# Casts of the input between the casts of weight tile 1, and half a cell in place of useless products

## What was changed

- TensorE: the 17 products of `keep_warm` are gone. The first input half (k 0 to 3) of cell (0, 1) is computed in two parts of 256 tokens, one ahead of `turn_weight(0, 1)`, one ahead of the second half of cell (0, 0). The two halves of tile 2's low-rank product stand around `subtract_wh(0, 1)`. Six slices of cell (0, 2) instead of four come before `turn_weight(1, 0)`.
- ScalarE: it fills tile 1 with the lowest code, which GpSimd did. `x_hi(4)` comes before `w_hi(0, 0)`, the chunks 7 to 11 each one place earlier among the masks, and `x_hi(12)`, `x_hi(13)` between the casts of weight tile 1.
- VectorE: `x_turn(5)` to `x_turn(11)` come earlier, and so does the turn of cell (0, 0); tile 2's low-rank addition moves ahead of `x_turn(15)` and of the turn of cell (0, 2).
- GpSimd: `begin(1)` is gone, `x_lo(4)` precedes `normalise(1)`, and `normalise(2)` comes right behind `x_lo(12)`, ahead of `begin(2)` and `x_lo(13)`; before, it followed `x_lo(14)`.

```diff
+            def tokens_part(part):
+
+                pe.wait_ge(s_xl, XC + 2 * (part + 1))
+                for k in range(KH):
+                    toks, dst = slice(N + 2 * P * part, N + 2 * P * (part + 1)), acc[:, 1, 2 * P * part:2 * P * (part + 1)]
+                    nc.tensor.matmul(dst, wh[:, 0, k, :], xh[:, k, toks], start=k == 0 and part == 0, stop=False)
+                    nc.tensor.matmul(dst, wh[:, 0, k, :], xl[:, k, toks], start=False, stop=False)
+                    nc.tensor.matmul(dst, wl[:, 0, k, :], xh[:, k, toks], start=False, stop=False)
+
...
             cell_half(0, 0, 0)
-            keep_warm(1, 7)
+            tokens_part(0)
             turn_weight(0, 1)
+            low_rank_first(2, (0,))
             subtract_wh(0, 1)
-            keep_warm(1, 4)
+            low_rank_first(2, (1,))
+            tokens_part(1)
             cell_half(0, 0, 1)
-            for h in range(2):
-                cell_half(0, 1, h)
-            low_rank_first(2)
-            pe.wait_ge(s_evac, 1)
-            keep_warm(0, 6)
-            cell_half(0, 2, 0)
+            cell_half(0, 1, 1)
+            cell_part(0, 2, range(0, 6))
             turn_weight(1, 0)
-            cell_part(0, 2, range(4, 6))
+            cell_part(0, 2, range(6, 7))
             subtract_wh(1, 0)
-            cell_part(0, 2, range(6, 8))
+            cell_part(0, 2, range(7, 8))
...
+            x_hi(4)
             w_hi(0, 0)
-            x_hi(4)
             w_low(0, 0)
-            for k in range(4, TH):
-                first_mask(1, k)
+            first_mask(1, 4)
             x_hi(5)
+            first_mask(1, 5)
+            first_mask(1, 6)
             x_hi(6)
+
+            act.wait_ge(s_s0, 2)
+            nc.scalar.copy(v[:, 1, :].rearrange("p (k a d) -> p k a d", k=KT, a=NA),
+                           scaled0[:, 1, :, :].unsqueeze(3).to_broadcast([P, KT, NA, Q])).then_inc(s_init1, 1)
+            x_hi(7)
             mask(1, 0)
-            mask(1, 1)
             w_hi(0, 1)
-            x_hi(7)
+            x_hi(8)
             w_low(0, 1)
-            for k in range(2, TH):
+            for k in range(1, TH):
                 mask(1, k)
-                if k < 6:
-                    x_hi(6 + k)
-            for h in range(2):
-                w_hi(1, h)
-                w_low(1, h)
-            for n in range(12, NX):
-                x_hi(n)
+                if k < 4:
+                    x_hi(8 + k)
+            w_hi(1, 0)
+            w_low(1, 0)
+            x_hi(12)
+            w_hi(1, 1)
+            x_hi(13)
+            w_low(1, 1)
+            x_hi(14)
+            x_hi(15)
...
                 if k == 1:
                     add_low_rank(1, 0)
                     add_low_rank(1, 1)
+                    x_turn(5)
                 if k in (3, 5):
-                    x_turn(5 if k == 3 else 6)
+                    x_turn(6 if k == 3 else 7)
             finish(0, 1)
-            x_turn(7)
+            x_turn(8)
             for k in range(TH):
                 for h in range(2):
                     pick(1, k, h)
-                if k < 4:
-                    x_turn(8 + k)
-                if k == 4:
+                if k < 3:
+                    x_turn(9 + k)
+                if k == 3:
                     evacuate(0, 0)
             for h in range(2):
                 finish(1, h)
             evacuate(0, 1)
-            for n in range(12, NX):
+            for n in range(12, 15):
                 x_turn(n)
-            evacuate(0, 2)
             for h in range(2):
                 add_low_rank(2, h)
+            x_turn(15)
+            evacuate(0, 2)
...
-            for n in range(4):
+            for n in range(5):
                 x_lo(n)
-            begin(1)
-            x_lo(4)
             normalise(1)
-            for n in range(5, NX - 2):
+            for n in range(5, 13):
                 x_lo(n)
+            normalise(2)
             begin(2)
-            x_lo(NX - 2)
-            normalise(2)
-            x_lo(NX - 1)
+            for n in range(13, NX):
+                x_lo(n)
```

More of the change, by code:

```diff
@@ L130, in cond_residual_kernel @@
         s_xT, s_xh, s_xl = sem("x_transposed"), sem("xh_ready"), sem("xl_ready")
+        s_init1 = sem("second_codes_begun")
         s_minus, s_wd = sem("minus_identity_ready"), sem("wh_subtracted")
@@ L250, in _, with low_rank_first @@
                     last.then_inc(s_bt, 1)
-            def low_rank_first(j):
+            def low_rank_first(j, halves=(0, 1)):
                 if j >= 2:
                     pe.wait_ge(s_sum, 2 * (j - 1))
-                for h in range(2):
+                for h in halves:
                     last = nc.tensor.matmul(acc[:, BANK_D + 2 * (j % 2) + h, :], bfull[:, j, :], aw[0:R, N * h:N * (h + 1)],
                                             start=True, stop=True)
-                last.then_inc(s_delta, 1)
+                if halves[-1] == 1:
+                    last.then_inc(s_delta, 1)
             def low_rank(j):
@@ L270, in low_rank @@
                 last.then_inc(s_delta, 1)
-            def keep_warm(bank, count):
-                for _ in range(count):
-                    nc.tensor.matmul(acc[:, bank, :], minus[:, :], xh[:, 0, 0:N], start=True, stop=True)
             def turn_weight(j, h):
@@ L577, in pick @@
                 if k == 0 and h == 0:
-                    dve.wait_ge(s_init, j + 1)
+                    if j == 1:
+                        dve.wait_ge(s_init1, 1)
+                    else:
+                        dve.wait_ge(s_init, max(j, 1))
                 if k >= 1:
```

## The computation

```python
lora_delta = lora_B @ lora_A * (LORA_ALPHA / LORA_RANK)        # (1024 x 64) @ (64 x 1024), factor 0.5
cb = codebook / jnp.clip(jnp.max(jnp.abs(codebook)), 1e-08)
scale = jnp.exp(scale_log)
wg = (weight + lora_delta).reshape(O, I // GROUP, GROUP)       # groups of 128
normalized = wg / scale
thresholds = (cb[:-1] + cb[1:]) * 0.5
idx = jnp.searchsorted(thresholds, normalized, side='left')
quantized = cb[idx]
w_q = (quantized * scale).reshape(O, I)                        # apart from rounding
w_eff = w_q + lora_delta
return x + x @ w_eff.T                                         # x: 8 x 256 x 1024
```

## Baseline

| | before |
|---|---|
| median of three runs (lowest to highest) | 238.44 us (237.86 to 238.93) |
| profiled execution, its own time | 237.67 us |
| its span, first to last instruction | 235.9 us |
| mean granted TensorE clock | 0.986 |
| TensorE products, busy | 209.4 us, 89% |
| VectorE busy | 146.8 us, 62% |
| ScalarE busy | 98.4 us, 42% |
| GpSimd busy | 66.9 us, 28% |

### One profiled run, no edit

The page is one execution under the profiler, slowest core; times in us unless marked ns, Lnnn a source line. Parts: engine busy times, 40 slices in busy tenths (PEclk is TensorE's granted clock), DMA queues, the critical chain, the costliest instruction groups (busy, mean ns, idle before and its releaser), DMA issues.

```text
span 235.9 us, 2630 instructions
## 1 busy us (share of the span) xinstructions
PE 209.4 (89%) x919; PEld 167.8 (71%) x919; DVE 146.8 (62%) x249; ACT 98.4 (42%) x110; POOL 66.9 (28%) x41
## 2 busy tenths in 40 slices
PE   0950788999937999999999999999999999999993
PEld 0510566678825888888888888888888888888893
DVE  0999999996009943866486648664866488421110
ACT  3679779804827304530453045304530453000000
POOL 1189888920999104000400040004000300000000
PEclk9999999999995999999999999999999999999999
DMA  5999999990004440730003438300044440001455
GB/s 125 223 232 225 226 228 227 230 208 3 0 0 89 92 89 0 178 90 0 3 8 81 97 83 178 89 0 3 4 86 95 86 89 0 0 0 36 100 108 114
DMA packets 47100, 21.96 MB, mean 93 GB/s; under 512 B 37744, under 2 KB 45936, under 8 KB 47088
## 3 DMA queue, kind: packets, MB, share of 16 engines
q1 hardware_dynamic: 44768, 21.51, 42.8%
q10 hardware_dynamic: 2320, 0.30, 0.8%
HBM read 13.41 MB, written 8.39 MB: 92 GB/s over the span
## 4 chain that ended last, share of the span: by engine, by line
PE 77%; DVE 9%; POOL 4%; issue 3%; ACT 3%; DMA 1%; ACTq 1%; DVEq 0%
PE acc L315 23%; PE acc L317 22%; PE acc L316 22%; DVE v L583 4%; POOL xl L724 3%; PE acc L286 3%; ACT masks L410 1%; DVE xt_whole L565 1%; DMA logs<-in_L_cond_scale_log_dram 1%; PE acc L275 1%; PE acc L269 1%; PE acc L268 1%; PE acc L334 1%; PE acc L333 1%; PE acc L332 1%
## 5 line engine op out<-in xcount | busy, mean ns | idle before, releaser
L315 PE MATMUL acc<-xh,wh 128*128 128x512 f32 x248 | 99.9, 403 | 6.0 <-DVE osb L612 5.3
L317 PE MATMUL acc<-xh,wl 128*128 128x512 f32 x248 | 98.4, 397 | 0.0
L316 PE MATMUL acc<-xl,wh 128*128 128x512 f32 x248 | 98.3, 396 | 0.0
L583 DVE COPY_PREDICATED v<-masks,acc 128x512 f32<-128x512 int32 x112 | 74.2, 726 | 14.0 <-ACT masks L410 12.9
L410 ACT ACTIVATE masks<-un,nthr 128x1024 f32<-128x1024 f32 x49 | 55.7, 1152 | 27.5 <-DVE v L583 21.3
L315 PEld LDWEIGHTS acc<-xh,wh 128*128 128x128 f32 x248 | 47.6, 192 | 16.9 <-DVE osb L612 5.7
L317 PEld LDWEIGHTS acc<-xh,wl 128*128 128x128 f32 x248 | 47.5, 192 | 10.3
L316 PEld LDWEIGHTS acc<-xl,wh 128*128 128x128 f32 x248 | 47.6, 192 | 9.5
L612 DVE STREAM_TRANSPOSE osb<-acc 128x512 f32<-128x512 f32 x31 | 22.2, 715 | 49.1 <-PE acc L317 49.1
L724 POOL TENSOR_TENSOR xl<-xt_whole,xh 128x1024 fp32r<-128x1024 f32 x16 | 38.0, 2394 | 13.0 <-ACT xh L393 13.0
L718 POOL TENSOR_TENSOR un<-un,rscale 128x1024 f32<-128x1024 f32 x7 | 13.3, 1901 | 93.5 <-DVE un L573 93.5
(11 more groups left out here) (68 smaller groups left out, 99.5 us busy)
## 6 DMA issues: line engine op xcount, KB each, us to landing
out_dram<-osb SPq DMA_DIRECT2D x60, 128.0 KB, 2.5
un<-in_L_cond_weight_dram SPq DMA_DIRECT2D x32, 128.0 KB, 3.6
xraw<-in_x_dram SPq DMA_DIRECT2D x24, 128.0 KB, 4.6
osb<-in_x_dram SPq DMA_DIRECT2D x24, 128.0 KB, 6.4
xh_landing<-in_x_dram SPq DMA_DIRECT2D x16, 128.0 KB, 7.8
a_whole<-in_L_cond_lora_A_dram SPq DMA_DIRECT2D x2, 256.0 KB, 4.8
v<-in_L_cond_lora_B_dram SPq DMA_DIRECT2D x4, 64.0 KB, 2.6
out_dram<-osb SPq DMA_DIRECT2D x4, 64.0 KB, 2.0
```

The source lines that it names most:

```text
L315: nc.tensor.matmul(acc[:, n % 2, :], wh[:, j % 2, k, :], xh[:, k, toks], start=k == 0, stop=False)
L316: nc.tensor.matmul(acc[:, n % 2, :], wh[:, j % 2, k, :], xl[:, k, toks], start=False, stop=False)
L317: last = nc.tensor.matmul(acc[:, n % 2, :], wl[:, j % 2, k, :], xh[:, k, toks], start=False, stop=k == KT - 1)
L583: nc.vector.copy_predicated(v_half(j, h), m.bitcast(I32), codes[:, k + 1, j, :, h].unsqueeze(2).unsqueeze(3) .to_broadcast([P, NA, KH, Q]) ...
```

## A guess before measuring

The prediction took TensorE to bound the kernel from 50 us on and to set the pace behind 85 us. Sum: 238.44 - 6.9 (wait and low clock) - 1.8 (cell (0, 2)) + 0.6 = about 230.3 us, range 227.8 to 234.3.

## Measured

| | before | after |
|---|---|---|
| median of four runs (lowest to highest) | 238.57 us (237.86 to 238.93) | 229.39 us (228.78 to 231.36) |
| profiled execution's span | 235.9 us | 227.0 us |
| mean granted TensorE clock, profiled execution | 0.986 | 1.000 |
| TensorE products, busy | 209.4 us, 89% | 204.4 us, 90% |

What follows compares the result with a forecast made beforehand.

Steps and rivals of the forecast that it cites:

- The wait ahead of cell (1, 2) goes: TensorE's 5.28 us wait for VectorE's turn of cell (1, 0) should vanish, as normalise(2) starts earlier: 5.3 us gained.
- The low clock behind the wait goes: TensorE's 14 products between 72.48 and 77 us should take 2.9 us instead of 4.5: 1.6 us gained.
- Cell (0, 2), the third cell, starts 1.8 us earlier: GpSimd's fifth subtraction should end near 47.3 us instead of 48.92, so TensorE starts this cell earlier: 1.8 us gained.
- Some 2 us of idling ahead of cell (0, 2), and perhaps a low clock behind it: TensorE, through with cell (0, 1) by 45.5 us, should idle some 2 us; a low clock may cost up to 1.6.
- 0.6 us taken off for this and for slips: Allowance against the gains for a possible low clock after the idling at cell (0, 2) and for slips: 0.6 us.
- the main term: Behind 67 us on TensorE, the wait and the low clock should both go: 5.3 + 1.6 = 6.9 us.

## Afterwards

### Why the prediction was right, and where its terms were off

The main cause: before the change TensorE stood still for 5.4 us ahead of cell (1, 2), from 67.05 to 72.48 us, and ran at the low clock behind it, because the turn of cell (1, 0) on VectorE stood behind tile 2's first pick, this behind ScalarE's first mask, and this behind GpSimd's normalisation of tile 2, which came after two more input subtractions and a fill. With the order around these operations changed alone in the kernel before (the normalisation, two input casts and tile 2's low-rank addition moved up, the 17 products of no use left where they were), the kernel took 232.05 us beside 239.31 us: 7.3 us, where the whole change brought 9.2. With GpSimd's order and the input casts put back in the changed kernel it took 237.89 us, with the wait of 5.30 us back and a clock of 0.59 behind it.

Point by point:

- *The wait ahead of cell (1, 2) goes.* Forecast 5.3 us, measured 5.43 us from product to product. The turn of cell (1, 0) was put at 64.5 us and ended at 63.94; the cell before ended at 65.60, forecast 65. So TensorE has a reserve of 1.6 us: the turn may come that much later at no cost. With GpSimd's order alone put back, the first mask came 4.0 us later and the cell 2.4 us later, so the reserve is used up first.
- *The low clock behind the wait goes.* Right, with its size too small. The forecast took 14 products from 72.48 to 77 us at 0.21 us each. Both figures go back to counts of windows (2 + 12 products, and 17 us over 81 products) and are misread. The two products counted from 67 to 73 us are the last one before the wait (at 66.82 us) and the one at 72.48, which the next window counts again; the starts show 12 products. And 0.21 us is a mean that mixes in short transposes of 128 columns: products of 512 columns start every 0.227 us. By the starts nine products took 4.01 us in place of 2.04, so 2.0 us.
- *Cell (0, 2), the third cell, starts 1.8 us earlier.* Measured 1.96 us. The forecast named the earlier inputs and the half cell moved into TensorE's waits. The second is shown to be needed: with TensorE's list put back alone cell (0, 2) began 2.1 us later than in the changed kernel although its inputs were there, and the kernel took 231.16 us, beside 238.96 us of the kernel before on the same chip. That the inputs are needed too is only argued, from the end of their subtraction at 48.92 us before the change; and which move brings them earlier (the fill of tile 1 taken off GpSimd, or the earlier turns and casts) was not tested.
- *Some 2 us of idling ahead of cell (0, 2), and perhaps a low clock behind it.* The wait is 2.13 us. In the profiled execution the clock stayed at 1.00. It did fall there in a profiled execution of the kernel with the input casts alone put back, where TensorE's list is the same up to this wait: 0.72 from 47 to 53 us, and 1.7 us lost. That kernel's mean clock was 0.991 or less in three of four executions. One run of the changed kernel, at 231.36 us, had a mean clock of 0.993, which fits but isn't located, since that run left no trace. Six products of no use in the wait kept the mean at 0.999 or above in four of four runs, with no gain that can be measured.
- *0.6 us taken off for this and for slips.* The size came out by coincidence. 0.61 us went elsewhere than to the clock: cells (0, 2) to (1, 1) with tile 1's turns took 18.49 us in place of 17.88. Some 0.4 us of it are two waits for ScalarE's casts of tile 1, as TensorE has one slice of cell (0, 2) instead of two to fill each with. With TensorE's list alone put back this part is regained: cell (0, 2) starts 2.1 us later than in the changed kernel, but the low-rank product of tile 3 only 1.5 us later.

The terms measured are 5.43 + 2.02 + 1.96 - 0.61 = 8.8 us, against 5.3 + 1.6 + 1.8 - 0.6 = 8.1 forecast; the time was 229.39 us for a forecast of 230.3. The term that was mis-sized most is the low clock, 2.0 us for a forecast of 1.6.

Which edit carried the main term was left open by the forecast. GpSimd's order is the larger: put back alone it delays tile 2's normalisation by 5.7 us and cell (1, 2) by 2.4 us, while the casts put back alone delay the normalisation by 2.9 us (the low clock of that execution taken off) and leave a wait of 0.16 us ahead of the cell. Together they delay the normalisation by 8.7 us and the cell by 5.4 us, more than the sum for the cell, as each alone first eats the same reserve of 3.2 us: 1.6 us at ScalarE, whose first mask waits for earlier work of its own list, and 1.6 us at TensorE.

On the clock, the Trainium skill, "TensorE: Matmul & The Clock Gate", section "Part 1: The HAM clock gate", says that the array has two states, 1.2 and 2.4 GHz, and that activity lifts it out of the lower one. By its figures products of 512 columns start every 426.7 ns or 215.7 ns. The traces agree for the lower (0.43 us behind the waits) and have 0.227 us for the upper, which decides here. The section also calls the count of slow products at a kernel's start "run-variable". The traces agree: of the first twelve products of cell (0, 0), where TensorE's list is the same, all twelve started at the slow spacing in the changed kernel, and only six with GpSimd's order and the casts put back.

### What to carry to other kernels

Follow the last wait back through all engines and look for work in their lists that nobody on that chain needs yet: here one normalisation of 1.90 us, moved ahead of two subtractions and a fill, two casts moved between others, and one low-rank addition moved up on VectorE gave 7.3 us together. Work out how much reserve the chain has after the move, at every engine on it: a delay costs only what goes beyond it, so two edits undone singly may look small while undone together they cost nearly everything (237.89 us here, beside 239.31 us before the change). Put useful work into waits in place of products of no use, but see that TensorE's list and its inputs get earlier together: earlier inputs alone gave nothing at cell (0, 2). And count products by their starts in the timeline, not by windows, whose edges count a product twice.

### What the runs showed of the hardware

A wait of about 2 us may or may not cost the clock: behind 2.13 us it was 1.00 in one execution and 0.72 in another, behind 2.29 us 1.00, behind 5.3 us low in both profiled executions that had such a wait (0.56 and 0.59). Shorter waits are no assurance either: with GpSimd's order and the casts put back, products of 256 columns started every 0.21 us in place of 0.12 from 38.69 to 40.77 us (granted clock 0.75 from 38 to 44), behind waits of 0.25 and 0.86 us and a stretch of transposes and low-rank products.

At TensorE's first products of cell (0, 0), the windows show a granted clock of 1.00 while products start every 0.43 us, as at the lower of the two levels, in the changed kernel for twelve products. That it is the lower level is concluded from this spacing, the same as behind the long waits:

```profile
26.00:32.00 6.00, 5.21 (x12) 3.80 (x13) 5.79 (x8) 4.79 (x7) 6.00 (x4) 1.00 1.13 226
```

```profile
30.25 0.63 PE L312 MATMUL acc<-xh,wh 128*128 128x512 f32 x1
30.68 0.63 PE L313 MATMUL acc<-xl,wh 128*128 128x512 f32 x1
31.10 0.63 PE L314 MATMUL acc<-xh,wl 128*128 128x512 f32 x1
```

So in such a stretch the clock is better read from the spacing of equal products than from that column alone. And products of 256 columns kept about the same price per column as those of 512 here, 0.12 us each, so cutting half a cell in two parts of tokens cost nearly nothing by itself.
